# An expert stage of 80 tiles: from a loop of eight with waits on registers to straight-line code with deeper rings

### Which function is being tuned?

```python
logits = x @ w_router.T                               # x: the normalised tokens
_, top_idx = jax.lax.top_k(logits, 1)
mask = jax.nn.one_hot(top_idx, 16, dtype=logits.dtype).sum(axis=1)
scores = jax.nn.sigmoid(logits) * mask
masked_inputs = scores.T[:, :, None] * x[None, :, :]
gate_up = jnp.einsum('eth,ehf->etf', masked_inputs, gate_up_proj)
gate, up = jnp.split(gate_up, 2, axis=-1)
expert_out = jnp.einsum('etf,efh->eth', up * jax.nn.silu(gate), down_proj)
out = shared + expert_out.sum(axis=0)
```

### What does the change do?

The loop goes, and all 80 tiles are written out on every engine, so that each wait is on a constant and the semaphore increments behind waits in this stage (`pass_wait`) are gone. The row ring has 16 slots in place of 8, in another of the four attention stacks, so SyncE waits for one more attention batch before it loads the first row. The result ring has 8 slots in place of 4. TensorE loaded one or two expert numbers in each tile's code; now it loads those of a block ahead of each eighth tile, in one call of up to ten numbers (the two tiles before the block are loaded again). The number of numbers loaded in all is 98 in both.

```diff
@@ -42,6 +42,8 @@
 PAIRS = TOKENS // PAIR
 PT = PAIR // P
 SORTED = TILES + EXPERTS
+RING = 16
+BLOCK = 8
 EPS = 1e-5
 FAR = -float(2.0**100)
 ROW = D + 4
@@ -242,14 +244,14 @@
         rev_bf, tile_bf, first, ends_bf = (scratch_bf(5760 + 80 * k, 160) for k in range(4))
         small = [scratch(7424 + 80 * k, 80) for k in range(8)]
         top, score, row_count, n_tiles, ends_a, ends, base, slot_f = small
-        late, late2 = (stack[b][:, :, :, :].rearrange("p h c n -> p (h c n)").bitcast(F32) for b in range(2))
-        ring = late[:, 0:8 * ROW].rearrange("p (r c) -> p r c", c=ROW)
+        late, late2, late3 = (stack[b][:, :, :, :].rearrange("p h c n -> p (h c n)").bitcast(F32) for b in range(3))
+        ring = late3[:, 0:RING * ROW].rearrange("p (r c) -> p r c", c=ROW)
         rowT = late[:, 1100:1100 + 2 * P].rearrange("p (r c) -> p r c", c=P)
         e_th = late[:, 1400:1400 + 2 * F].rearrange("p (r c) -> p r c", c=F)
         e_gated = late2[:, 2100:2100 + 2 * F].rearrange("p (r c) -> p r c", c=F)
         e_h = late[:, 2300:2300 + 2 * F].rearrange("p (r c) -> p r c", c=F)
         e_hT = late[:, 2900:2900 + 2 * F].rearrange("p (r c) -> p r c", c=F)
-        e_y = late[:, 3500:3500 + 4 * D].rearrange("p (r c) -> p r c", c=D)
+        e_y = late2[:, 0:8 * D].rearrange("p (r c) -> p r c", c=D)
 
...
         shared_used = [sem(f"shared_used{b}") for b in range(2)]
         max_split, max_loaded = sem("max_split"), sem("max_loaded")
         recip_done, tanh_done, bo_added = sem("recip_done"), sem("tanh_done"), sem("bo_added")
-        row_loaded = [sem(f"row_loaded{r}") for r in range(8)]
+        row_loaded = [sem(f"row_loaded{r}") for r in range(RING)]
         row_turned, rowT_done, gu_out, e_tanh_done, e_gated_done, h_done = (
             sem(n) for n in ("row_turned", "rowT_done", "gu_out", "e_tanh_done", "e_gated_done", "h_done"))
...
         out_stored, last_stored = sem("out_stored"), sem("last_stored")
         v_zeroed = sem("v_zeroed")
 
@@ -337,26 +339,18 @@
             for i in (14, 15):
                 emit(i, Step())
 
-        def over_sorted(eng, emit):
-
-            for s in range(8):
-                emit(s, None)
-            with eng.Fori(0, SORTED // 8 - 2) as turn:
-                for s in range(8, 16):
-                    emit(s, turn * 8)
-            for s in range(SORTED - 8, SORTED):
-                emit(s, None)
+        def over_sorted(emit):
+
+            for s in range(SORTED):
+                emit(s)
...
+            sp.wait_ge(second_out, ITEMS * (BATCHES - 1))
             for b in range(2):
                 sp.wait_ge(sent[b], 16 * TILES // 2)
             by_tile = sorted_dram.rearrange("(s p) c -> s p c", p=P)
 
-            def load_row(s, ahead):
-                if ahead is not None or s >= 8:
-                    sp.wait_ge(y_sent[s % 4], plus((s - 8) // 4 * 16 + 16, ahead, 4))
-                    pass_wait(sp)
-                src = by_tile[s] if ahead is None else by_tile[bass.ds(ahead + s, 1), :, :].rearrange("a p c -> (a p) c")
-                sp.dma_start(ring[:, s % 8, :], src).then_inc(row_loaded[s % 8], 16)
-
-            over_sorted(sp, load_row)
-
-
-            for r in range(4):
-                sp.wait_ge(y_sent[r], 16 * SORTED // 4)
+            def load_row(s):
+                if s >= RING:
+                    sp.wait_ge(y_sent[s % 8], 16 * ((s - RING) // 8 + 1))
+                sp.dma_start(ring[:, s % RING, :], by_tile[s]).then_inc(row_loaded[s % RING], 16)
+
+            over_sorted(load_row)
+
+
+            for r in range(8):
+                sp.wait_ge(y_sent[r], 16 * SORTED // 8)
 
...
-            def send_back(s, ahead):
-                pool.wait_ge(y_done, plus(s + 1, ahead))
-                pass_wait(pool)
+            def send_back(s):
+                pool.wait_ge(y_done, s + 1)
                 nc.gpsimd.indirect_dma_start(
-                    out, bass.IndirectOffsetOnAxis(ring[:, s % 8, D:D + 1].bitcast(U32), 0),
-                    e_y[:, s % 4, :], None, bounds_check=TOKENS - 1, oob_is_err=False,
-                    compute_op=ALU.add).then_inc(y_sent[s % 4], 16)
-
-            over_sorted(pool, send_back)
+                    out, bass.IndirectOffsetOnAxis(ring[:, s % RING, D:D + 1].bitcast(U32), 0),
+                    e_y[:, s % 8, :], None, bounds_check=TOKENS - 1, oob_is_err=False,
+                    compute_op=ALU.add).then_inc(y_sent[s % 8], 16)
+
+            over_sorted(send_back)
...
 
             experts = {}
 
-            def expert_tile(s, ahead):
-                def load_expert_of(s):
-                    at = expert_of[0:1, s + 2:s + 3] if ahead is None else expert_of[0:1, bass.ds(ahead + s + 2, 1)]
-                    _, got = nc.values_load_multi_w_load_instructions(at, engines=[pe.engine], min_val=0, max_val=EXPERTS - 1)
-                    experts[s] = got[0]
-
-                if s % 8 == 0:
-                    load_expert_of(s)
-
+            def load_experts(s):
+
+                first, end = max(s - 2, 0), min(s + BLOCK, SORTED)
+                _, got = nc.values_load_multi_w_load_instructions(
+                    expert_of[0:1, first:end], engines=[pe.engine], min_val=0, max_val=EXPERTS - 1)
+                experts.update(zip(range(first, end), got))
+
+            def expert_tile(s):
                 def turn_row(s):
-                    if ahead is None:
-                        pe.wait_ge(row_loaded[s % 8], 16 * (s // 8 + 1))
-                    else:
-                        pe.wait_ge(row_loaded[s % 8], ahead * 2 + 16 * (s // 8 + 1))
-                    wait_count(pe, rowT_done, s - 1, ahead)
-                    nc.tensor.transpose(second_bank[s % 2][:, 0:P], ring[:, s % 8, 0:D], ident).then_inc(row_turned, 1)
+                    pe.wait_ge(row_loaded[s % RING], 16 * (s // RING + 1))
+                    wait_count(pe, rowT_done, s - 1)
+                    nc.tensor.transpose(second_bank[s % 2][:, 0:P], ring[:, s % RING, 0:D], ident).then_inc(row_turned, 1)
 
                 def turn_h(s):
-                    wait_count(pe, h_done, s + 1, ahead)
-                    wait_count(pe, e_hT_done, s - 1, ahead)
+                    wait_count(pe, h_done, s + 1)
+                    wait_count(pe, e_hT_done, s - 1)
                     for f in range(2):
                         last = nc.tensor.transpose(att_bank[s % 2][:, f * P:(f + 1) * P], e_h[:, s % 2, f * P:(f + 1) * P], ident)
                     last.then_inc(h_turned, 1)
 
                 def down(s):
-                    wait_count(pe, e_hT_done, s + 1, ahead)
-                    wait_count(pe, y_done, s - 1, ahead)
+                    wait_count(pe, e_hT_done, s + 1)
+                    wait_count(pe, y_done, s - 1)
                     for f in range(2):
                         last = nc.tensor.matmul(shared_bank[s % 2][:, 0:D], e_hT[:, s % 2, f * P:(f + 1) * P],
                                                 dn_sb[:, bass.ds(experts[s] * (2 * D) + f * D, D)], start=(f == 0), stop=(f == 1))
                     last.then_inc(y_out, 1)
 
-                if s == 0 and ahead is None:
+                if s % BLOCK == 0:
+                    load_experts(s)
+                if s == 0:
                     turn_row(0)
                 if s + 1 < SORTED:
                     turn_row(s + 1)
-                wait_count(pe, rowT_done, s + 1, ahead)
-                wait_count(pe, h_done, s - 1, ahead)
+                wait_count(pe, rowT_done, s + 1)
+                wait_count(pe, h_done, s - 1)
                 nc.tensor.matmul(first_bank[s % 2][:, :], rowT[:, s % 2, :], gu_sb[:, bass.ds(experts[s] * (2 * F), 2 * F)],
                                  start=True, stop=True).then_inc(gu_out, 1)
 
-                if s % 8 < 2 and s >= 8:
-                    load_expert_of(s - 2)
-                if s % 8 < 7:
-                    load_expert_of(s + 1)
                 if s >= 1:
                     turn_h(s - 1)
                 if s >= 2:
@@ -985,7 +970,7 @@
                     down(s - 1)
                     down(s)
 
-            over_sorted(pe, expert_tile)
+            over_sorted(expert_tile)
 
...
                     own.link(nc.vector.tensor_reduce(which[:, 0:SORTED], compare, AX.X, ALU.add))
-                    own.mark(nc.vector.tensor_scalar(expert_of[:, 2:2 + SORTED], which[:, 0:SORTED], float(E - 1), None, ALU.min))
+                    own.mark(nc.vector.tensor_scalar(expert_of[:, 0:SORTED], which[:, 0:SORTED], float(E - 1), None, ALU.min))
...
             add_rest(BATCHES - 1, plain)
 
 
-            def expert_tile(s, ahead):
-                wait_count(dve, e_tanh_done, s + 1, ahead)
-                wait_count(dve, h_done, s - 1, ahead)
+            def expert_tile(s):
+                wait_count(dve, e_tanh_done, s + 1)
+                wait_count(dve, h_done, s - 1)
...
+                wait_count(dve, h_turned, s - 1)
```

(64 more changed lines are left out.)

### What did one profiled run look like?

The page is one execution under the profiler, slowest core; times in us unless marked ns, Lnnn a source line. Parts: engine busy times, 40 slices in busy tenths (PEclk is TensorE's granted clock), DMA queues, the critical chain, the costliest instruction groups (busy, mean ns, idle before and its releaser), DMA issues.

```text
span 835.0 us, 20564 instructions
## 1 busy us (share of the span) xinstructions
PE 755.5 (90%) x5972; PEld 443.4 (53%) x5973; DVE 491.8 (59%) x1358; ACT 386.9 (46%) x978; POOL 384.3 (46%) x425
## 2 busy tenths in 40 slices
PE   4776499999999999999999999999999888899894
PEld 4753255455555555555555555555555555555552
DVE  7973588776565665666556565565662345455552
ACT  2231154555545455454554545545555344444441
POOL 4742020358536263452624515235120277777775
PEclk9986699999999999999999999999999899999997
DMA  9432586244362543625335252342401044444440
GB/s 279 142 83 67 110 191 131 39 87 101 75 141 66 100 90 64 132 66 108 88 67 116 54 98 53 64 85 52 83 28 41 16 64 63 61 58 61 62 59 8
DMA packets 113382, 70.04 MB, mean 84 GB/s; under 512 B 9728, under 2 KB 106624, under 8 KB 113344
## 3 DMA queue, kind: packets, MB, share of 16 engines
q1 hardware_dynamic: 82512, 43.69, 26.1%
q0 software_dynamic: 15696, 15.10, 10.7%
q10 hardware_dynamic: 15136, 10.78, 4.8%
HBM read 21.26 MB, written 23.36 MB: 53 GB/s over the span
## 4 chain that ended last, share of the span: by engine, by line
PE 65%; DMA 14%; DVE 6%; issue 6%; SPq 3%; POOL 3%; ACT 1%; POOLq 0%; DVEq 0%; ACTq 0%
PE bank L826 18%; PE bank L793 9%; PE bank L805 7%; DMA stack<-maxT 6%; PE bank L782 6%; PE bank L972 4%; PE bank L769 4%; PE bank L855 3%; SPq L396 3%; DMA out<-stack 2%; PE bank L852 2%; POOL out L564 2%; PE bank L836 2%; PE bank L775 2%; PE bank L962 2%
## 5 line engine op out<-in xcount | busy, mean ns | idle before, releaser
L1166 DVE TENSOR_REDUCE neg_max<-bank 128x2 f32<-128x256 f32 (+1 forms) x512 | 230.9, 456 | 210.0 <-PE bank L793 203.8
L657 ACT ACTIVATE probs<-bank 128x320 f32<-128x320 f32 (+1 forms) x512 | 206.5, 410 | 208.3 <-PE bank L805 205.0
L826 PE MATMUL bank<-probs,v_sb 128*18 128x160 f32 (+1 forms) x2048 | 218.6, 292 | 0.1
L805 PE MATMUL bank<-stack 123*128 123x160 bf16 (+1 forms) x1024 | 149.1, 226 | 13.3 <-DMA stack<-maxT 13.2
L793 PE MATMUL bank<-stack 120*128 120x128 bf16 (+1 forms) x1024 | 152.1, 231 | 5.2 <-DVE neg_max L1166 4.9
L564 POOL DMA_INDIRECT out<-stack x80 | 124.5, 1557 | 43.9 <-issue 31.6
L793 PEld LDWEIGHTS bank<-stack 120*128 120x128 bf16 x1024 | 76.9, 99 | 125.9 <-issue 106.7
L527 POOL TENSOR_TENSOR x_res<-x_res,bo_sb 128x512 f32<-128x512 f32 x16 | 20.3, 1268 | 246.2 <-DVE x_res L1197 246.1
L826 PEld LDWEIGHTS bank<-probs,v_sb 128*18 128x18 f32 x2048 | 61.8, 96 | 60.6 <-issue 0.4
L805 PEld LDWEIGHTS bank<-stack 123*128 123x128 bf16 x1024 | 81.4, 98 | 19.5 <-DMA stack<-maxT 12.6
L972 PE MATMUL bank<-gu_sb,stack 128*128 x160 | 86.5, 622 | 0.3 <-ACT stack L706 0.2
(11 more groups left out here) (125 smaller groups left out, 1017.2 us busy)
## 6 DMA issues: line engine op xcount, KB each, us to landing
stack<-parts SPq DMA_DIRECT2D x192, 128.0 KB
sorted_keep<-blank ACTq DMA_DIRECT2D x10, 528.0 KB, 6.9
stack<-sorted_keep SPq DMA_DIRECT2D x80, 66.0 KB, 2.0
x_res<-in_x SPq DMA_DIRECT2D x16, 256.0 KB, 4.8
xnT_keep<-dn_sb ACTq DMA_DIRECT2D x16, 256.0 KB, 3.5
xnT<-xnT_keep SPq DMA_DIRECT2D x16, 256.0 KB, 6.4
gu_sb<-in_wgu POOLq DMA_DIRECT2D x16, 256.0 KB
out<-x_res SPq DMA_DIRECT2D x15, 256.0 KB, 6.7
```

Source lines behind the costliest of these rows:

```text
L657: act.activation(probs[:, j % 4, :, 0:width], second_bank[j % 2][:, :].rearrange("p (u w) -> p u w", u=2)[:, :, 0:width], ACT.Exp).then_in ...
L805: last = nc.tensor.matmul(second_bank[j % 2][:, u * 256:u * 256 + width], stack[n % SLOTS][0:ROWS_K, h, 1, k0:k0 + P], stack[n % SLOTS][0: ...
L826: last = nc.tensor.matmul(att_bank[n % 2][row:row + 2 * (DH + 1), col:col + width], values[:, place * (DH + 1):(place + 2) * (DH + 1)], pr ...
L1166: nc.vector.tensor_reduce(neg_max[:, n % 2, j % 2, 2 * (j // 2):2 * (j // 2) + 2], first_bank[j % 2][:, :].rearrange("p (u w) -> p u w", u ...
```

### How fast was the old version?

| quantity | value |
|---|---|
| time, median of 3 runs | 834.62 us (834.32 to 835.91) |
| time of the profiled execution | 836.8 us |
| its span in the trace | 835.0 us |
| PE busy over the span | 755.5 us (90%) |
| DVE, ACT, POOL busy | 491.8 us (59%), 386.9 us (46%), 384.3 us (46%) |
| window 700 to 720 us: PE, DVE, ACT, POOL busy | 18.28, 10.35, 8.92, 15.42 us |
| window 700 to 720 us: granted TensorE clock | 1.00 |

### What did the forecast say?

GpSimd's indirect DMA alone was to set the expert stage's pace, with TensorE running ahead. From 834.6 us, 15.8 us of stalls were taken off, giving 818.8, and 1 us added for late blocks: 820 us, range 815 to 831.

### Faster or slower?

The kernel now needs 4.6% more time.

The changed kernel took 875.48 us (median of 4 runs, 871.68 to 877.09), the kernel before 834.98 us: a ratio of 1.046, with a 95% interval of 1.043 to 1.050. It is 40.5 us slower. The profiled execution of the changed kernel took 871.68 us, with a span of 869.9 us; that is the fastest of its four runs, and 34.9 us more than the span before (835.0 us). What follows accounts for the 34.9 us; the 5.6 us more between the medians stand in no kept trace.

A forecast was written before the change was run, and what follows sets the result against it.

The forecast's parts named there:

- GpSimd's pace: Expert stage: GpSimd's indirect DMA alone sets the pace, 1.86 us a tile, 148.3 us for 80 sends.
- the gain of rings and straight-line code: Expert stage: larger rings and no loop edges remove the late results, saving 15.8 us of stalls between sends.
- the later start of the row loads: Start of the expert stage: costs nothing; the first send stays at 665 us, waiting for the last plain store.
- the gap of 0.30 us: Between GpSimd's indirect DMAs with nothing late: kept at 0.30 us after the change.
- the removed semaphore increments: Expert stage: worth nothing, since the 0.30 us gap between GpSimd's indirect DMAs was kept.
- The cost of a block of loads: TensorE, ten expert-number loads before a block: 1 to 2 us a block if they overlap, covered by spare time.
- 1.8 us to spare: TensorE's spare time in the expert stage: 0.22 us a tile, 1.8 us a block.
- its strongest rival: TensorE: ten loads run one after another with range checks, about 4.7 us a block; about 842 us; no chance given.
- The granted clock: TensorE in the expert stage: no term for it; a tile every 1.64 us where nothing stalls it.

The follow-up runs named there:

- split block: The changed kernel with each block's ten loads in two calls of five, ahead of its first and fourth tile; 869.1 us in one run, 1.038 of the kernel before.

### Why was the prediction wrong?

The main cause is the place of the loads of expert numbers. The kernel before had ten single loads in eight tiles, nine of them behind a matmul; the change gathers them into one call of ten ahead of every eighth tile. There TensorE's sequencer issued nothing else until the last number was checked, and TensorE stood still for 4.9 us, nine times; behind each stall the granted clock was down as well, and the next tiles took 2.4 us more. With the numbers loaded one by one behind a matmul, and all else of the change kept, the kernel took 821.9 us beside 837.1 of the kernel before; with the blocks of ten it took 875.5 beside 835.0.

- **GpSimd's pace and the gain of rings and straight-line code: right, once the loads are out of the way.** The prediction held that without late results 80 indirect DMAs need 1.557 + 0.30 us each and that the later start of the row loads costs nothing; it forecast 820 us, 0.982 of the kernel before. With single loads the sends took 148.7 us (148.3 forecast) from 664.6 us on, each gap between two of them 0.30 or 0.31 us, and the time was 0.983 of the kernel before, or 821.9 us. With the small rings put back into that kernel it took 827.5 us: the rings give 5.6 us, and 9.7 us come from the rest, in which the missing loop, the constant waits and the fewer loads were not parted. So the gap of 0.30 us held, but that the removed semaphore increments give nothing is not shown.
- **The cost of a block of loads: the step that failed.** The prediction sized it at 1 to 2 us of TensorE's time, on the supposition that ten loads overlap, and set that against 1.8 us to spare. The stall is 4.9 us. The load instruction takes 2.43 us, and the checks follow one after another: about 0.28 us a number, from the end of the last load (837.3 us) to the last check (840.1 us). The trace before had numbers that pointed to this. A single load took 0.6 to 0.7 us from its start to its check (653.2 to 653.9 us the first, 818.6 to 819.2 the last), and at the loop's edge, where two loads stand behind one matmul, TensorE already stood still by issue for 0.61 us (from 724.70). The prediction named 4.7 us a block as its strongest rival, nearly the measured size, but its range ended at 831 us and did not reach it.
- **The granted clock: not in the sum at all.** Even the rival came to 842 us only (its own terms, 834.6 and 178 less 168.5, give 844). TensorE was taken to go on at 1.64 us a tile behind a stall. In fact the clock fell to 0.50 while it stood still, and two tiles took 3.59 and 2.12 us, 2.43 over the pace. Nine times that is 21.9 us. About 0.38 of each 2.43 us is lost behind a stall at full clock too (there the first tile took 2.02 us in place of 1.64); the rest, about 18 us in all, is the clock. With useless matmuls queued ahead of the loads the clock stayed at 1.00 and the time fell to 856.0 us, though the loads took as long. The Trainium skill, "TensorE: Matmul & The Clock Gate", section "What's actually happening", says that "activity releases the throttle"; this trace agrees, with 0.50 from 736 us on, in mid-stall, and 1.00 again from 743 us.

The sum of TensorE's stage in the changed kernel: 80 x 1.64 = 131.2, nine stalls 44.1, slow tiles behind them 21.9, together 197.2; measured from the first row turn to the last matmul, 201.7 us (656.5 to 858.2). The other 4.5 us are put down to the stage's first tiles, which ran at a clock of 0.50 too (656 to 660 us), and its last ones. The kernel before needed 168.6 us, 37.4 over 80 x 1.64, so the 33.1 us more of TensorE's stage account for nearly all of the 34.9 us between the two profiled spans.

Of the 4.9 us, 1.3 are an accident of layout. The change moved the numbers from column 2 on to column 0 on, so that the ten of a block start at columns 6, 14 and so on. Starting at 8, 16 and so on, the same ten took 1.11 us in place of 2.43, the stall was 3.56 us, and the kernel took 853.3 us in one run. Eight numbers with none loaded twice took 0.62 us, and the kernel 840.6 us in one run: no gain on the 837.1 us of the kernel before. Stalls of 2.5 to 2.6 us remained, and the clock fell behind 6 of 9 of them. Only these columns were tried, and why the start column matters stays open.

### What carries over to other kernels?

Count a sequencer's own work (register loads and their checks) by where it stands, not by its number: spread out one by one behind matmuls, 0.6 us each left no stall here, two behind one matmul left 0.61 us, and ten gathered in front of a block left the engine idle for 4.9 us. When TensorE gets a new idle time, add what follows it; here the tiles behind a stall of 4.9 us lost 2.4 us more, most of it by the clock. And when several changes come together, price each with the others in place: here two were worth 1.7%, and the third cost more than three times that.

### What did the runs show of the hardware?

- One load of several registers by TensorE's sequencer: 8 numbers from columns divisible by eight took 0.62 us (78 ns each; the stage's first call 0.78 us), 10 took 1.11 us, but 10 from columns 6, 14 and so on took 2.43 us (243 ns each), 5 of a split block 1.24 us (248 ns each), and 8 from column 2 took 2.13 us (266 ns each). One alone took 0.30 us. The Trainium skill, "Runtime: NRT & Kernel Launch", section "Instruction fetch mechanics", gives about 200 ns a register even in bulk, for the register loads that the runtime puts in. Here the calls from the other columns took 243 to 266 ns a number and those from columns divisible by eight 78 and 111 ns, so for these loads the measured numbers go.
- The range check of each loaded number adds 146 + 18 ns of instructions, about 0.28 us with the gaps, and ten of them in a block took ten times that.
- The length of an idle time of 2.3 to 3.7 us did not tell whether the clock would fall: 2.30, 2.62 and 3.54 us were followed by 0.50, while 2.34, 2.64 and 3.64 us were not. It fell in 6 of 9 idle times of 2.5 to 2.6 us or behind them, in 5 of 9 of 3.5 to 3.7 us, and in all nine of 4.9 to 5.0 us.
- TensorE's queue held 16 matmul instructions (5.3 us of work) while its sequencer went on to ten loads and their checks, which had been a stall of 4.9 us: no idle time showed between those matmuls and the next tile.
